# Windowed attention: who evacuates queries, values and probabilities, and where the values' bias is added

**Profile.** How to read it: one execution, slowest core, us unless ns; L and a number is a source line. 1 busy time by engine, 2 the same in 40 slices (tenths; PEclk the granted TensorE clock), 3 DMA queues, 4 the chain that set the end, 5 groups by cost and what they waited for, 6 DMA issues and landing times. The chain is left out here.

```text
span 10524.1 us, 229112 instructions
## 1 busy us (share of the span) xinstructions
PE 9201.9 (87%) x78376; PEld 6597.1 (63%) x78376; DVE 7963.9 (76%) x13904; ACT 5980.4 (57%) x9543; POOL 2234.5 (21%) x900
## 2 busy tenths in 40 slices
PE   0499899989998889989995999999969999999999
PEld 0377777777777677767774777777744454455554
DVE  8777777777777777777775888888847777777777
ACT  0366666666666666666664777777745555333333
POOL 0233343434343333333330000000002222000000
PEclk9999999999999999999998999999989999999999
DMA  9512121212121121212127156666349999444444
GB/s 407 154 39 43 39 43 39 43 39 43 39 43 39 38 42 39 43 39 43 39 43 75 28 68 68 69 69 69 45 117 368 363 373 342 153 182 169 175 175 167
DMA packets 1906980, 1159.24 MB, mean 110 GB/s; under 512 B 1623732, under 2 KB 1764790, under 8 KB 1863350
## 3 DMA queue, kind: packets, MB, share of 16 engines
q1 hardware_dynamic: 1773238, 1015.11, 37.5%
q10 hardware_dynamic: 133120, 134.23, 3.9%
HBM read 746.48 MB, written 402.65 MB: 109 GB/s over the span
## 5 line engine op out<-in xcount | busy, mean ns | idle before, releaser
L672 POOL TENSOR_TENSOR attn_kb<-attn_kst,attn_mask 64x2048 f32<-64x2048 f32 x512 | 1841.0, 3596 | 2947.1 <-ACT attn_kst L817 2922.4
L724 PE MATMUL attn_scores<-attn_kb,attn_qb 128*128 128x256 f32 x8192 | 2089.3, 399 | 205.7 <-issue 204.9
L724 PEld LDWEIGHTS attn_scores<-attn_kb,attn_qb 128*128 128x128 f32 x8192 | 1495.9, 192 | 483.7 <-issue 215.6
L449 PE MATMUL scan_conv<-scan_u,scan_cw 128*128 128x512 f32 x3072 | 1404.4, 593 | 14.6 <-DVE scan_u L403 14.6
L892 DVE TENSOR_TENSOR attn_ss<-attn_scores,attn_mx 128x1024 f32<-128x1024 f32 x1024 | 1254.3, 1225 | 67.7
L838 ACT COPY attn_pts<-attn_turned 128x512 f32<-128x512 f32 x1024 | 599.2, 585 | 1162.3 <-PE attn_turned L735 1162.3
L889 DVE TENSOR_REDUCE attn_mx<-attn_scores 128x16 f32<-128x1024 f32 x1024 | 1243.7, 1215 | 7.4 <-PE attn_scores L724 7.4
L832 ACT ACTIVATE attn_ss<-attn_ss 128x1024 f32<-128x1024 f32 x1024 | 1085.4, 1060 | 239.9 <-DVE attn_ss L892 216.1
L735 PE MATMUL attn_turned<-attn_ident,attn_ss 128*128 128x128 f32 x8192 | 1094.7, 278 | 38.3 <-DVE attn_pts L899 38.3
L908 DVE RECIPROCAL attn_rz<-attn_outputs 128x16 f32<-128x16 f32 x1024 | 262.7, 257 | 1090.7 <-PE attn_outputs L758 1082.7
L735 PEld LDWEIGHTS attn_turned<-attn_ident,attn_ss 128*128 128x128 f32 x8192 | 943.2, 144 | 69.9 <-issue 66.1
(11 more groups left out here) (164 smaller groups left out, 15912.3 us busy)
## 6 DMA issues: line engine op xcount, KB each, us to landing
attn_xt<-in_x SPq DMA_DIRECT2D x256, 512.0 KB, 4.2
proj_raw<-cat SPq DMA_DIRECT2D x128, 1024.0 KB, 6.7
proj_raw<-in_x SPq DMA_DIRECT2D x128, 1024.0 KB, 8.8
y<-proj_ys ACTq DMA_DIRECT2D x128, 1024.0 KB, 6.5
scan_y<-y SPq DMA_DIRECT2D x64, 2048.0 KB, 7.6
out<-scan_out SPq DMA_DIRECT2D x256, 512.0 KB, 4.8
cat<-attn_lo SPq DMA_DIRECT2D x4096, 16.0 KB
mix_images<-in_x SPq DMA_DIRECT2D x16, 4096.0 KB, 45.1
```

The lines of the kernel that those rows point to most:

```text
L449: last = nc.tensor.matmul(pc[c][:], cw[:, d, :], u[c][:, :, d:d + H2], start=(d == 0), stop=(d == 2))
L672: last = nc.gpsimd.tensor_tensor(kb[k][s][r, 8 * half:8 * half + 8], kst[half][r].unsqueeze(2).to_broadcast([64, 8, HEADS, 64]), mask[r].u ...
L724: last = nc.tensor.matmul(ps[c % 2][:, w], qb[k][s][:, q], kb[k][s][:, q].rearrange("p h t -> p (h t)"), start=True, stop=True)
```

**Old kernel.**

| what | before |
|---|---|
| median of the runs | 10540.72 us |
| the profiled execution: time, span | 10525.9 us, 10524.1 us |
| TensorE (PE) busy over the span | 9201.9 us, 87% |
| VectorE (DVE), ScalarE (ACT) busy | 7963.9 us, 76%; 5980.4 us, 57% |
| PE, DVE, ACT busy of the 1000 us from 2000 to 3000 us (attention) | 902.83, 765.61, 627.58 us |
| granted TensorE clock there | 0.98 |
| VectorE's copy of half the probabilities (L899) | 681 ns each, 1024 of them |
| VectorE's maxima, subtraction (L889, L892), 2000 to 2500 us | 1215, 1225 ns each |
| VectorE's two normalising steps (L908, L910), same stretch | 257, 291 ns each |
| ScalarE's exponentials, copy of the outputs (L832, L844), same stretch | 1060, 386 ns each |
| VectorE's values, one of four pieces of a half tile (L879) | 420 ns each |

**Computes.**

```python
def _local_mixer(x1, w_qkv, b_qkv, pos_emb):          # x1: the 32 first channels, in windows of 64 pixels
    qkv = jnp.einsum('bnc,dc->bnd', xw, w_qkv) + b_qkv
    q, k, v = jnp.split(qkv, 3, axis=-1)
    q, k, v = (heads(q), heads(k), heads(v))          # four heads of eight channels
    q = q * hc ** (-0.5)
    sim = jnp.einsum('bhic,bhjc->bhij', q, k) + pos_emb
    attn = jax.nn.softmax(sim, axis=-1)
    out = jnp.einsum('bhij,bhjc->bhic', attn, v)
...
x1 = _local_mixer(x[..., :half], w_qkv, b_qkv, pos_emb)
x2 = _global_mixer(x[..., half:], amp_w, amp_b, pha_w, pha_b)
cat = jnp.concatenate([x1, x2], axis=-1)
out = jnp.einsum('bhwc,dc->bhwd', cat, proj_w) + proj_b
```

**Modification.** Queries: ScalarE evacuates the first two of the four 32-partition pieces, VectorE the other two (`queries`). Values: each engine takes one half of the partitions of the source, with plain copies (`value_columns`); the values' bias is not added there any more. Probabilities: in blocks 0 to 5 ScalarE copies both halves, the first when half of the transposes is done; in blocks 6 and 7 VectorE still copies the second half. Since the probabilities of a row sum to one, the values' bias is carried through the projection: `project` multiplies it by the projection's weights once and adds the result to the bias there.

```diff
@@ -234,7 +237,12 @@
                             elif not last:
                                 turn(i + 1, 0)
                             mix(i, k)
-                    pe.wait_ge(const, 48)
+                    pe.wait_ge(const, 64)
+                    for parity in range(2):
+                        last = nc.tensor.matmul(py[0][64 * parity:64 * parity + 64, 0, 0:1], weights[0:HALF, :], bv[:],
+                                                start=True, stop=True)
+                    last.then_inc(carried, 1)
+                    pe.wait_ge(biased, 1)
                     turn(0, 0)
                     rounds(pe, body)
 
@@ -305,6 +314,8 @@
                             nc.vector.bn_stats(
                                 stats[:, bass.ds(t, 1), :].rearrange("p a s -> p (a s)"),
                                 ys[half][:, w0:w0 + 8, :].rearrange("p w h -> p (w h)")).then_inc(counted.sem, 1)
+                    v.wait_ge(carried, 1)
+                    nc.vector.tensor_tensor(bias[:], bias[:], py[0][:, 0, 0:1], ALU.add).then_inc(biased, 1)
                     place(0, 1, 0, v, nc.vector.tensor_copy)
                     copy(0, 0)
                     rounds(v, body)
...
+        def value_columns(k, half, odd, copy):
+
+            for hh in range(2):
+                last = copy(vb[k][64 * hh:64 * hh + 64, 8 * half + odd:8 * half + 8:2, :, hh, 0:HC],
+                            pb[64 * odd:64 * odd + 64].rearrange("p (j e s c) -> p j e s c", j=4, e=2, c=HC)[:, :, hh])
+            return last
+
...
@@ -692,10 +710,16 @@
 
                     T = m * 2 + k
                     half = piece % 2
-                    before = (v_ready.done(T * 2 - 1), xn_ready.done(T * 2), xn_ready.done(T * 2 + 1), k_staged.done(T * 2),
-                              k_staged.done(T * 2 + 1), q_ready.done(T * 2), q_ready.done(T * 2 + 1), v_ready.done(T * 2))[piece]
-
-                    pe.wait_ge((v_ready, xn_ready, xn_ready, k_staged, k_staged, q_ready, q_ready, v_ready)[piece].sem, before)
+                    if piece in (0, 7):
+                        for e in (v_a, v_v):
+                            pe.wait_ge(e.sem, e.done(T * 2 - 1 if piece == 0 else T * 2))
+                    elif piece < 3:
+                        pe.wait_ge(xn_ready.sem, xn_ready.done(T * 2 + piece - 1))
+                    elif piece < 5:
+                        pe.wait_ge(k_staged.sem, k_staged.done(T * 2 + piece - 3))
+                    else:
+                        for e in (q_a, q_v):
+                            pe.wait_ge(e.sem, e.done(T * 2 + piece - 5))
                     if piece < 2:
                         pe.wait_ge(xr_ready.sem, xr_ready.done(T))
                         for v_ in range(4):
@@ -717,7 +741,8 @@
                     s = c // 4
                     if c == 0:
                         pe.wait_ge(k_ready.sem, k_ready.done(T * 2 + 1))
-                        pe.wait_ge(q_ready.sem, q_ready.done(T * 2 + 1))
+                        pe.wait_ge(q_a.sem, q_a.done(T * 2 + 1))
+                        pe.wait_ge(q_v.sem, q_v.done(T * 2 + 1))
                     pe.wait_ge(less_ready.sem, less_ready.done(g - 2))
                     for w in range(4):
                         q = c % 4 + 4 * w
@@ -728,19 +753,20 @@
                 def turn(m, k, c):
                     g = (m * 2 + k) * 8 + c
                     pe.wait_ge(exp_ready.sem, exp_ready.done(g))
-                    pe.wait_ge(p_a.sem, p_a.done(g - 1))
-                    pe.wait_ge(p_v.sem, p_v.done(g - 1))
                     e = ss[c % 4][:].rearrange("p (w h) t -> p w (h t)", w=8)
-                    for w in range(8):
-                        last = nc.tensor.transpose(pt[:, w, :], e[:, w, :], ident[:])
-                    last.then_inc(p_turned.sem, 1)
+                    for half in range(2):
+                        pe.wait_ge(p_ready[half].sem, p_ready[half].done(g - 1))
+                        for w in range(4 * half, 4 * half + 4):
+                            last = nc.tensor.transpose(pt[:, w, :], e[:, w, :], ident[:])
+                        last.then_inc((p_half, p_turned)[half].sem, 1)
 
                 def outputs(m, k, c):
                     g, T = (m * 2 + k) * 8 + c, m * 2 + k
                     s = c // 4
-                    pe.wait_ge(p_a.sem, p_a.done(g))
-                    pe.wait_ge(p_v.sem, p_v.done(g))
-                    pe.wait_ge(v_ready.sem, v_ready.done(T * 2 + 1))
+                    for e in p_ready:
+                        pe.wait_ge(e.sem, e.done(g))
+                    for e in (v_a, v_v):
+                        pe.wait_ge(e.sem, e.done(T * 2 + 1))
                     pe.wait_ge(o_ready.sem, o_ready.done(g - 1))
                     for w in range(4):
                         for a_ in range(2):
@@ -819,12 +845,14 @@
                     elif piece < 6:
                         a.wait_ge(q_made.sem, q_made.done(T * 2 + half))
                         for s in range(2):
-                            for w in range(2):
-                                r = slice(64 * s + 32 * w, 64 * s + 32 * w + 32)
-                                last = nc.scalar.activation(qb[k][s][r, 8 * half:8 * half + 8, 64 * w:64 * w + 64],
-                                                            pb[r].rearrange("p (q t) -> p q t", q=8), ACT.Identity,
-                                                            bias=bqs[r, 0:1], scale=HC ** -0.5)
-                        last.then_inc(q_ready.sem, 1)
+                            r = slice(64 * s, 64 * s + 32)
+                            last = nc.scalar.activation(qb[k][s][r, 8 * half:8 * half + 8, 0:64],
+                                                        pb[r].rearrange("p (q t) -> p q t", q=8), ACT.Identity,
+                                                        bias=bqs[r, 0:1], scale=HC ** -0.5)
+                        last.then_inc(q_a.sem, 1)
+                    else:
+                        a.wait_ge(v_made.sem, v_made.done(T * 2 + half))
+                        value_columns(k, half, 1, nc.scalar.copy).then_inc(v_a.sem, 1)
 
                 def exponentials(m, k, c):
                     g = (m * 2 + k) * 8 + c
@@ -833,9 +861,12 @@
 
                 def fetch(m, k, c):
                     g = (m * 2 + k) * 8 + c
-                    a.wait_ge(p_turned.sem, p_turned.done(g))
+                    a.wait_ge(p_half.sem, p_half.done(g))
                     a.wait_ge(o_made.sem, o_made.done(g - 2))
-                    nc.scalar.copy(pts[c % 2][:, 0:4], pt[:, 0:4]).then_inc(p_a.sem, 1)
+                    nc.scalar.copy(pts[c % 2][:, 0:4], pt[:, 0:4]).then_inc(p_low.sem, 1)
+                    if c < 6:
+                        a.wait_ge(p_turned.sem, p_turned.done(g))
+                        nc.scalar.copy(pts[c % 2][:, 4:8], pt[:, 4:8]).then_inc(p_high.sem, 1)
 
                 def gather(m, k, c):
                     g = (m * 2 + k) * 8 + c
@@ -872,15 +903,17 @@
 
                     T = m * 2 + k
                     v.wait_ge(v_made.sem, v_made.done(T * 2 + half))
-                    for odd in range(2):
-                        src = slice(64 * odd, 64 * odd + 64)
-                        for hh in range(2):
-                            dst = slice(64 * hh, 64 * hh + 64)
-                            last = nc.vector.tensor_tensor(
-                                vb[k][dst, 8 * half + odd:8 * half + 8:2, :, hh, 0:HC],
-                                pb[src].rearrange("p (j e s c) -> p j e s c", j=4, e=2, c=HC)[:, :, hh],
-                                bv[src, hh].unsqueeze(1).to_broadcast([64, 4, 8, HC]), ALU.add)
-                    last.then_inc(v_ready.sem, 1)
+                    value_columns(k, half, 0, nc.vector.tensor_copy).then_inc(v_v.sem, 1)
+
+                def queries(m, k, half):
+                    T = m * 2 + k
+                    v.wait_ge(q_made.sem, q_made.done(T * 2 + half))
+                    for s in range(2):
+                        r = slice(64 * s + 32, 64 * s + 64)
+                        last = nc.vector.tensor_scalar(qb[k][s][r, 8 * half:8 * half + 8, 64:128],
+                                                       pb[r].rearrange("p (q t) -> p q t", q=8), HC ** -0.5, bqs[r, 0:1],
+                                                       ALU.mult, ALU.add)
+                    last.then_inc(q_v.sem, 1)
 
                 def maxima(m, k, c):
                     g = (m * 2 + k) * 8 + c
@@ -896,7 +929,7 @@
                     g = (m * 2 + k) * 8 + c
                     v.wait_ge(p_turned.sem, p_turned.done(g))
                     v.wait_ge(o_made.sem, o_made.done(g - 2))
-                    nc.vector.tensor_copy(pts[c % 2][:, 4:8], pt[:, 4:8]).then_inc(p_v.sem, 1)
+                    nc.vector.tensor_copy(pts[c % 2][:, 4:8], pt[:, 4:8]).then_inc(p_high.sem, 1)
 
                 def normalise(m, k, c):
                     g = (m * 2 + k) * 8 + c
@@ -953,8 +988,11 @@
```

(47 more changed lines are left out.)

**After the run.** Change in run time: -4.8%.

The kernel takes 10038.54 us, median of four runs (10035.32 to 10044.19); the kernel before, run beside it, took 10545.79 us (10532.62 to 10554.57). The ratio is 0.952, with a 95% interval of 0.9508 to 0.9532: 507 us, or 4.8%, faster.

The account below looks back on a forecast made before the run. The prediction took TensorE, at 4.44 us per attention turn, as the bound; removing four turns' excess of 2.65 us per tile gives 339 us: 10541 - 339 + 5, about 10207 us, 8 in 10 between 10110 and 10350 us.

Parts of the forecast that it names:

- the query turns would lose their 0.98 and 1.00 us: Attention, two turns after ScalarE's four query pieces: 5.42 and 5.44 us fall to TensorE's 4.44 us, by 0.98 and 1.00 us.
- the two turns after the values would lose 0.26 and 0.41 us: Attention, turns following VectorE's four value pieces: 4.70 and 4.85 us fall to 4.44 us, by 0.26 and 0.41 us.
- four turns carry the excess: Attention: two query turns and two after the values exceed 4.44 us by 2.65 us per tile, 339 us over 128 tiles.
- may gain a little more: Attention: turns with short preparations might gain slightly beyond the 339 us; no size given.
- the projection pays a few microseconds once for the carried bias: Projection: carrying the values' bias through it costs a few microseconds once, entered as 5 us added.
- the second copy on ScalarE might land on TensorE's path and cost 445 us: Attention, six blocks of eight: 0.58 us each, 445 us in all, ending near 10650 us; chance of slower 0.06.
- both engines stay just under TensorE's 4.44 us in a query turn (3.98 and 4.36 us): Attention, query turn: ScalarE has 3.98 us of work and VectorE 4.36 us, both barely under TensorE's 4.44 us.
- the stall at each loop end stays: Attention loop ends: the stall of some microseconds each remains unchanged.

**Why the prediction was too cautious.**

**The main cause.** A turn is one of the eight blocks of scores of a tile. TensorE was held in five of the eight turns, by ScalarE's run of four query pieces in two of them and by VectorE's backlog, four value pieces on top of its copy of the probabilities, in three. The change takes both away: the five turns fall by 0.96, 0.97, 0.21, 0.83 and 0.48 us to TensorE's own work, 3.45 us per tile, and the attention goes from 5189.2 to 4729.9 us. Added one after another, the parts were worth 180 us (the values split and their bias carried: 5009.2 us), 156 us (the queries split as well, and the transposes released in two halves: 4853.0 us; 36 of these 156 us lie at the loop ends) and 123 us (the copies of probabilities moved to ScalarE: 4729.9 us). The shares depend on the order: taken back alone from the whole change, the queries' split costs 272 us, the copies' move 123 us and the values' split at most 54 us. A page of the profile that reports VectorE busy 76% and ScalarE 57% shows none of this; the order of work inside a turn does. The Trainium skill, "Perfetto Trace Analysis", section "Optimizing Scalar/DVE Operations", says that where these engines are not saturated but cause bubbles on others, "breaking up instructions may allow work to be completed sooner". The trace agrees on the bubbles: TensorE's busy time rose from 902.83 to 958.48 us per 1000 us once they were gone. The remedy here was another, for the pieces kept their size and were shared between the two engines.

**That the query turns would lose their 0.98 and 1.00 us:** right. They lost 0.96 and 0.97 us, and with the queries put back on ScalarE these two turns alone returned, to 5.42 and 5.45 us, and the attention took 272 us more.

**That the two turns after the values would lose 0.26 and 0.41 us:** right for the first (0.21 us); for the second this is the step that failed. The prediction took 4.44 us, TensorE's time in a turn with keys or queries, as the floor of every turn. The turn from 3045.22 to 3050.07 us prepares x: its piece takes 0.60 us of TensorE and its floor is 4.03 us. It lost 0.83 us, twice the term.

**That four turns carry the excess:** wrong by one. The following turn, also with x, was counted as free, with "may gain a little more". It lost 0.48 us, for VectorE worked off the values' backlog in it too: with only the values split between the engines, this turn fell from 4.51 to 4.03 us. The two mis-sizings are 0.42 + 0.48 = 0.90 us per tile, 115 us in 128 tiles. The three other turns gave 0.10 us per tile less than forecast, 13 us, and the loop ends 17 us more; together that is the 120 us by which the attention's 459 us exceed the 339 us forecast. With the projection at its old length the kernel would still have taken about 10069 us, under the 10110 us at which the stated range began. Of the 168 us between the forecast and the measured time, 120 lie here and 35 in the projection (30.5 us less where 5 us more were forecast); the rest, some 12 us, is the distance between the profiled executions and the medians.

**That the projection pays a few microseconds once for the carried bias:** wrong in sign. The projection became 30.5 us shorter, since the new tile of the values' bias, 32 bytes per partition, moved the buffers behind it, and the tile from which y is stored from byte 105440 to 105472. Thirty-two unused bytes alone gave the kernel before the same projection (1065.2 us), and 32 more took the gain from the changed kernel (1106.1 us). With this tile at the same place, the projection takes 1064.4 us with the carried bias and 1065.2 us without it, so the bias itself cost nothing that can be measured here. The Trainium skill, "DMA: Bandwidth & Descriptors", section "How a descriptor splits into AXI transactions", says that a transaction must start at a multiple of 256 bytes and that a descriptor which starts elsewhere fetches bytes that it does not use. 105472 is such a multiple, 105440 and 105504 are not, so the three placements agree with it in that. The unused bytes alone do not give the size: 105440 lies 224 bytes past a multiple and 105504 only 32, yet the second had the longer projection (1106.1 against 1094.9 us). Why a stage with such stores moves fewer bytes stays open; no run here tried other places, such as multiples of 64 alone.

**That the second copy on ScalarE might land on TensorE's path and cost 445 us:** it did not. In a query turn ScalarE finished the copy of the outputs 0.3 us before TensorE loaded them (3026.72 against 3027.03 us), and the turns with keys, which got the second copy too, kept their 4.45 us.

**That both engines stay just under TensorE's 4.44 us in a query turn (3.98 and 4.36 us):** right for ScalarE, a little low for VectorE. Its two query pieces take 752 ns each, not 678, which makes 4.48 us of work in the turn. That is a little over TensorE's 4.45 us, but the turns around it leave room and TensorE does not wait. By the prediction's own test the turn would have grown; that it kept its length is luck as far as that step goes.

**That the stall at each loop end stays:** right, 3 to 4 us each time, before and after.

**What to carry to other kernels.**

In a loop whose turns carry different pieces, give each turn its own floor, from the leading engine's work in that turn; a floor taken from the longest kind hides what the short ones can gain. Follow a backlog until the late engine has caught up, not only to the next turn, and expect two reliefs of one engine to overlap: here the values' split was worth 180 us alone, and at most 54 us once the copy of the probabilities had left VectorE. Whenever a change adds or drops a small tile, look at what moves behind it: where a stage is bound by DMA, compare its GB/s before and after.

**What the runs showed that was not expected.**

Thirty-two bytes of placement were worth 30 to 42 us of 1095 in the projection, whose DMA engines were full: 373 to 381 GB/s in windows of 135 us with the stored tile at byte 105472, 359 to 372 GB/s at 105440 or 105504.

The same evacuation is cheaper on ScalarE than on VectorE here: 679 against 752 ns for a query piece, 587 against 680 ns for half of the probabilities, 390 against 412 ns for a value piece, all from PSUM. The Trainium skill, "Advanced Engine Details and Errata", section "TRN2 Errata", says that "ScalarE is closer to PSUM, VectorE is closer to SBUF"; the three pairs agree in direction.

The stall at a loop end, 3 to 4 us of nothing issued on TensorE once in two tiles, was not touched, and its sum varies by some 20 to 27 us between executions of the same attention code. After the change it is nearly all of TensorE's remaining idle time in the attention: 22.7 us of 500, in seven stalls, with no other wait of its matmuls in that stretch.
